# Cross-attention on one NeuronCore: causal mask added inside the vector engine's max instead of by a matmul, value products two steps behind, last head group in reversed chunk order, smaller initial lead

## The diff under test

The mask is now 512 columns wide, zero but for its last 128 columns, which hold the triangle. A diagonal unit has one matmul, and VectorE adds the mask (an offset slice of it that puts the triangle where the tile's diagonal lies) and takes the maximum in one tensor_tensor_reduce, which also writes the masked scores back to the bank. The value products run two steps behind the scores instead of one. In the last head group the chunks are taken from the longest (3) to the shortest (0). START goes from 0.08 to 0.045.

```diff
-CHUNKS = [(g, c) for g in range(NG) for c in range(NC)]
+CHUNKS = [(g, c if g < NG - 1 else NC - 1 - c) for g in range(NG) for c in range(NC)]
...
 LEAD = 0.12
-START, RAMP = 0.08, 0.5
+START, RAMP = 0.045, 0.5
+BEHIND = 2
...
-    for step in range(-1, NSTEP + 2):
+    for step in range(-1, NSTEP + BEHIND + 1):
...
-            if place == 2 and step - 2 in LAST_OF:
-                entries.append(("out", STEPS[step - 2][0]))
+            if place == 2 and step - BEHIND - 1 in LAST_OF:
+                entries.append(("out", STEPS[step - BEHIND - 1][0]))
...
-                g.affine_select(out=m.mask[:], in_=m.mask[:], compare_op=ALU.is_ge, fill=NEG, base=0,
+                g.affine_select(out=m.mask[:, CH - P:], in_=m.mask[:, CH - P:], compare_op=ALU.is_ge, fill=NEG, base=0,
                                 pattern=[[-1, P]], channel_multiplier=1).then_inc(s_one, 1)
...
-                    diag = k0 <= i * P < k0 + w
-                    last = pe.matmul(bank[:, 0:w], qs[0:STACK, g % 2, h * T + i * P:h * T + (i + 1) * P],
-                                     ks[0:STACK, g % 2, h * KT + k0:h * KT + k0 + w], start=True, stop=not diag)
-                    if diag:
-                        last = pe.matmul(bank[:, i * P - k0:w], m.identb[:], m.mask[:, 0:w - (i * P - k0)],
-                                         start=False, stop=True)
-                    return last
+                    return pe.matmul(bank[:, 0:w], qs[0:STACK, g % 2, h * T + i * P:h * T + (i + 1) * P],
+                                     ks[0:STACK, g % 2, h * KT + k0:h * KT + k0 + w], start=True, stop=True)
...
-                for n in range(NSTEP + 2):
+                for n in range(NSTEP + BEHIND + 1):
...
-                    if 1 <= n <= NSTEP:
-                        values(n - 1)
+                    if BEHIND <= n < NSTEP + BEHIND:
+                        values(n - BEHIND)
                     ring(n, 2)
...
-                    if n - 1 in LAST_OF:
-                        copy_sums(rho - 1)
+                    if n - BEHIND in LAST_OF:
+                        copy_sums(LAST_OF.index(n - BEHIND))
...
-                        v.reduce_max(mx_part[:, h * TPC + i % TPC, k0 // CH:k0 // CH + 1], bank[:, 0:w],
-                                     AX_X).then_inc(s_taken, 1)
+                        part = mx_part[:, h * TPC + i % TPC, k0 // CH:k0 // CH + 1]
+                        if k0 <= i * P < k0 + w:
+                            first = CH - P - (i * P - k0)
+                            v.tensor_tensor_reduce(out=bank[:, 0:w], in0=bank[:, 0:w], in1=m.mask[:, first:first + w],
+                                                   scale=1.0, scalar=NEG, op0=ALU.add, op1=ALU.max,
+                                                   accum_out=part).then_inc(s_taken, 1)
+                        else:
+                            v.reduce_max(part, bank[:, 0:w], AX_X).then_inc(s_taken, 1)
...
-            m.mask = sb("mask", [P, P], BF16, xa)
+            m.mask = sb("mask", [P, CH], BF16, xa)
```

## What the kernel has to compute

```python
# query: (1, 2048, 256) after layernorm; key = value = ctx: (1, 1601, 256); 16 heads of 16
q = (query @ Wq.T).reshape(B, Sq, H, dk).transpose(0, 2, 1, 3)
k = (key @ Wk.T).reshape(B, Sk, H, dk).transpose(0, 2, 1, 3)
v = (value @ Wv.T).reshape(B, Sk, H, dk).transpose(0, 2, 1, 3)
scores = einsum('bhqd,bhkd->bhqk', q, k) / sqrt(dk)
scores = where(tril(ones((Sq, Sk))), scores, -1e9)
p = softmax(scores, axis=-1)
x = einsum('bhqk,bhkd->bhqd', p, v)
return x.transpose(0, 2, 1, 3).reshape(B, Sq, D) @ Wo.T
```

## Where the time went without the edit

| what | value |
|---|---|
| median of 3 runs | 1321.49 us (1320.1 to 1325.03) |
| span of the profiled execution | 1318.4 us |
| cross-attention units, first to last maximum | 465.1 to 860.9 us |
| last result of cross-attention leaves p_ring | from 902.3 us |
| diagonal units with a mask matmul | 208 of 640 |
| share of the whole span: PE, DVE, ACT, POOL | 85%, 69%, 38%, 24% |

### Profiler output for the unedited kernel

How to read it: one execution, slowest core, us unless ns; L and a number is a source line. 1 busy time by engine, 2 the same in 40 slices (tenths; PEclk the granted TensorE clock), 3 DMA queues, 4 the chain that set the end, 5 groups by cost and what they waited for, 6 DMA issues and landing times. The chain is left out here.

```text
span 1318.4 us, 23174 instructions
## 1 busy us (share of the span) xinstructions
PE 1114.7 (85%) x8522; PEld 702.8 (53%) x8542; DVE 912.0 (69%) x1570; ACT 504.5 (38%) x664; POOL 314.5 (24%) x192
## 2 busy tenths in 40 slices
PE   4882444299999589999999999988899999999992
PEld 2451333267676223333333333325898888888882
DVE  5669999866647689888888888813765444444454
ACT  2340222146453205566666666674312111111120
POOL 3119999800004001000000000001463000000036
PEclk9896776599999859999999999999799999999997
DMA  5075766500001737006006000001394111111124
GB/s 186 1 247 196 249 222 224 191 0 0 0 0 48 153 79 88 2 2 88 1 2 78 11 2 2 1 2 64 147 417 141 48 48 48 48 48 48 48 66 144
DMA packets 59518, 111.73 MB, mean 85 GB/s; under 512 B 6013, under 2 KB 47934, under 8 KB 55998
## 3 DMA queue, kind: packets, MB, share of 16 engines
q1 hardware_dynamic: 56382, 102.46, 26.7%
q0 software_dynamic: 3072, 8.39, 2.0%
HBM read 66.40 MB, written 44.43 MB: 84 GB/s over the span
## 5 line engine op out<-in xcount | busy, mean ns | idle before, releaser
L875 DVE TENSOR_REDUCE mx_part<-p_ring 128x1 f32<-128x512 f32 (+4 forms) x640 | 333.5, 576 | 49.5 <-PE p_ring L791 31.9
L846 ACT ACTIVATE pw<-p_st 128x1024 f32<-128x1024 f32 (+4 forms) x296 | 258.1, 919 | 165.5 <-PE p_st L762 164.6
L791 PE MATMUL p_ring<-ks,qs 96*128 96x512 bf16 (+4 forms) x640 | 200.8, 355 | 21.0 <-DMA qs<-q_parts 12.4
L762 PE MATMUL p_st<-qs,ks 98*128 98x512 bf16 (+4 forms) x592 | 158.4, 355 | 1.8 <-ACT pw L846 1.1
L791 PEld LDWEIGHTS p_ring<-ks,qs 96*128 96x128 bf16 x640 | 58.8, 98 | 189.1 <-DVE mx_part L875 138.7
L779 PE MATMUL p_acc<-pw,vg 128*32 128x512 f32 (+4 forms) x1184 | 142.3, 553 | 2.5 <-POOL pw L861 2.0
L1440 ACT ACTIVATE h<-p_h 128x1024 f32<-128x1024 f32 x52 | 53.2, 1023 | 230.9 <-PE p_h L1054 230.9
L861 POOL TENSOR_SCALAR_AFFINE_SELECT pw<-pw 128x512 f32<-128x512 f32 (+1 forms) x52 | 33.0, 634 | 402.3 <-ACT pw L846 402.3
L1054 PE MATMUL p_h<-xT,w_sb 128*128 128x256 bf16 x1104 | 124.7, 273 | 1.3 <-DVE xT L1452 0.4
L1067 PE MATMUL p_y<-w_sb,xhl 128*128 x1104 | 124.3, 273 | 0.0
L1054 PEld LDWEIGHTS p_h<-xT,w_sb 128*128 x1104 | 107.1, 98 | 16.7 <-issue 4.2
(11 more groups left out here) (159 smaller groups left out, 1418.9 us busy)
## 6 DMA issues: line engine op xcount, KB each, us to landing
w_img<-whl SPq DMA_DIRECT2D x18, 1024.0 KB, 4.9
w_sb<-w_img SPq DMA_DIRECT2D x8, 2048.0 KB, 22.3
w<-in_L_ffn_routed_up SPq DMA_DIRECT2D x8, 1024.0 KB, 6.9
w<-in_L_ffn_routed_down SPq DMA_DIRECT2D x8, 1024.0 KB, 7.5
xb<-x_slots SPq DMA_DIRECT2D x26, 256.0 KB, 2.7
x_slots<-zeros SPq DMA_DIRECT2D x23, 256.0 KB, 3.3
y_slots<-ysb SPq DMA_DIRECT2D x23, 256.0 KB, 2.2
ks<-k_parts SPq DMA_DIRECT2D x24, 208.0 KB, 7.6
```

Source lines behind the costliest of these rows:

```text
L762: last = pe.matmul(p_st[0:keys[j], pair, h, off:CH], ks[:, g % 2, hh * KT + j * P:hh * KT + j * P + keys[j]], qs[:, g % 2, hh * T + c * CH ...
L791: last = pe.matmul(bank[:, 0:w], qs[0:STACK, g % 2, h * T + i * P:h * T + (i + 1) * P], ks[0:STACK, g % 2, h * KT + k0:h * KT + k0 + w], s ...
L846: a.activation(pw[0:keys[j], n % PRING, 2 * pair:2 * pair + 2, off:CH], p_st[0:keys[j], pair, :, off:CH], ACT.Exp, scale=1.0 / 4.0).then_i ...
L875: v.reduce_max(mx_part[:, h * TPC + i % TPC, k0 // CH:k0 // CH + 1], bank[:, 0:w], AX_X).then_inc(s_taken, 1)
```

## Expected

TensorE and VectorE were taken as coupled through three banks, VectorE then the tighter side. Unit stream 3 us earlier, little from START, values 2 us gain, last group +2 us: about 5 us less, 1316 us, range 1298 to 1336 us.

## On the chip

New time over old: 1.0097, so slower.

The changed kernel took 1336.13 us (median of 4 runs, 1334.93 to 1337.66) against 1322.41 us before in the same comparison: ratio 1.0097, 95% interval 1.0077 to 1.0117, so about 13 us slower. The profiled execution has a span of 1333.8 us against 1318.4 us.

The account below looks back on a forecast made before the run.

Parts of the forecast that it names:

- The term of the smaller START: Start of the main stream: begins some 3 us sooner, but little stays, as the second chunk's row entry is demanded almost at once.
- an end of the unit stream 3 us sooner: Cross-attention: VectorE's busy 351 us become 368 while its 45 us of idle time shrink to some 25.
- The way to a slower kernel: Fused operation costs 180 ns more than the maximum: VectorE carries 37 us more against 20 us idle, kernel about 1335 us.
- The fused operation on VectorE: Masked units: fused add and maximum costs the plain maximum's 683 ns plus an estimated 80 ns, 17 us over 208 units.
- What TensorE gave up: Cross-attention: mask matmuls leave TensorE, 11 us for 208 of them and perhaps 5 us more for their weight loads.
- The reversed last group: Last head group: reversed order leaves more short, latency-bound steps for the end, +2 us.
- Values two steps behind: Value products: running two steps behind hides the mask on GpSimd, 2 us.

## Review

### Why the forecast of a small gain was wrong

**The main cause.** The forecast was 1316 us, about 5 us less than before; the measured time was 1336.13 us. The kernel became about 13 us slower because START, the lead with which the maxima run ahead of the main stream at its beginning, went from 0.08 to 0.045. With START put back to 0.08 the changed kernel took as long as the kernel before (ratio 0.9999, 0.9984 to 1.0013). With START 0.045 alone the kernel before became 16 us slower (ratio 1.0121, 1.0100 to 1.0141). The trace of the changed kernel shows where the time lies: VectorE idle for 8.39 and 7.98 us before 500.16 and 536.52 us, 13.1 us less work from 490 to 550 us than before, and no loss from 600 to 650 us (43.54 against 43.10 us busy).

**The step that failed.** The term of the smaller START was sized at almost nothing: a main stream that begins some 3 us sooner, most of it given back because the row entry of the second chunk is demanded almost at once. It measured 13 us of loss. The first half of the step was right: the second chunk's first exponential began 3.6 us sooner than before (500.0 against 503.6 us). But the third chunk's began 4.5 us later (535.4 against 530.9 us). The step saw the demand, but not what follows it. The maxima of a chunk must be out four steps before its first main step, and the chunks grow. The entries up to the second chunk's row entry are 0.077 of the vector work, they are due in step 0, and START 0.045 has not put them in; START 0.08 had. Before the third chunk's first step the units need a lead of 0.089 of the vector work, and the goal that START and RAMP set gives 0.080. In both places the missing units are put in as a lump, 18 and 21 entries at once. In the second lump VectorE works alone, ScalarE stands (0.00 us of 8 from 518 to 526 us) and TensorE issues 15 matmuls. Behind each lump the count is ahead of the goal and no unit is issued for three steps, so VectorE stands, while the main stream runs on its own. The two streams take turns where they had overlapped. VectorE was busy for 55.15 of 60 us there before and had little room to catch up: its last maximum came 11.4 us later. This could have been read from the schedule's code, by counting the entries of each step; the profile of the kernel before had no row for it.

The lost work of VectorE and the lost time go together in every kernel that was measured with it. From 490 to 550 us VectorE was busy for 55.2 us before. With START 0.045 alone it was 14.4 us less, and the kernel 16 us slower; in the changed kernel 13.1 us less and 13 us slower; with the small START and entries demanded later 11.5 us less and 13 us slower; with the small START and a steeper rise 4.7 us less and 4 us slower; in the changed kernel with START 0.08 0.5 us less and not slower.

The sum of the forecast was also loose: an end of the unit stream 3 us sooner, 2 us of gain and 2 us of loss make 3 us, so 2 of the 5 us could only come from START, of which it said that little stays. The way to a slower kernel, 37 us more of work on VectorE against 20 us of idle time to win back, makes 17 us, that is 1338 us and not 1335. And VectorE's busy time from 465 to 861 us before was 349.5 us, not 351 us, which changes little.

**What tells the lead from the lumps.** With the small START but a RAMP of 1.0 instead of 0.5 (the lead grows twice as fast), which gives a lead of 0.114 where 0.089 is needed, the kernel was 4 us slower instead of 16. With the small START and row entries demanded 2 steps ahead instead of 4, which makes the lumps smaller and leaves the lead too small, it was still 13 us slower. Too small a lead therefore costs with large lumps and with smaller ones. The size of the lumps is not cleared by this: VectorE's two holes were 4.8 and 6.2 us there instead of 8.2 and 8.8 us, but TensorE's loads then waited 4.9 us for maxima that were on their way through DRAM. What each would cost without the other was not measured.

**The clock is a companion, not shown to be a cause.** From 490 to 550 us the granted clock was 0.96 before and 0.83 in the changed kernel. But the fastest kernel of the study had 0.87 in that stretch. Over the whole profiled execution the changed kernel and the same kernel with START 0.08 had the same mean granted clock, 0.918, and spans of 1333.8 and 1324.7 us. The second hole is as long as the first, though the granted clock was 0.95 in it (530 to 534 us) and 0.50 in the first (494 to 498 us). How much of the 13 to 16 us the lower clock adds, by making the main stream slower inside the first hole, was not separated from the holes.

**The fused operation on VectorE.** The step was right in sign and too dear. It was priced at 80 ns more than the plain maximum for each of 208 units, 17 us in all, with 180 ns as the way to a slower kernel. Moved alone, the mask cost VectorE 5.2 us (356.9 against 351.7 us busy from 465 to 905 us), 25 ns a unit, and the kernel was 2 us faster (ratio 0.9984, 0.9971 to 0.9997). The feared outcome of about 1335 us came out close in its number, but by luck, not by that way. The timeline of VectorE in the changed kernel shows why the read of the accumulator, which follows each fused operation, is so cheap:

```profile
486.28 0.69 DVE L874 CUSTOM_DVE_ANT_0 p_ring<-p_ring,mask 128x512 f32<-128x512 f32 x1
486.89 0.14 DVE L874 DVE_READ_ACCUMULATOR2_ANT mx_part<- 128x1 f32 x1
486.89 0.69 DVE L878 TENSOR_REDUCE mx_part<-p_ring 128x1 f32<-128x512 f32 x1
487.49 0.69 DVE L874 CUSTOM_DVE_ANT_0 p_ring<-p_ring,mask 128x512 f32<-128x512 f32 x1
```

A masked unit and a plain one take 487.49 - 486.28 = 1.21 us together. Two plain ones took 1.20 us before (five in a row took 3.07 us from the first start to the last end, each 0.68 us long, hence 0.60 us apart). The accumulator read starts together with the next maximum and runs beside it. The Trainium skill, page "VectorE: DVE Perf Modes", section "Two Vector instructions with no wait between them", says that an operation that writes out its accumulator is two instructions, the main one and a read; the trace agrees, with a read of 139 ns behind each fused operation. The columns cost about the same in both operations: from 128 to 512 columns (700 - 294) / 384 = 1.06 ns each in the fused one and (683 - 282) / 384 = 1.04 ns in the plain one, although the fused one also reads the mask and writes the bank. The same page of the Trainium skill, section "Why PSUM operands drop a tier", holds float32 operations with a PSUM operand to the basic rate, and these two rates agree with it.

**What TensorE gave up.** The prediction had 11 us of mask columns and perhaps 5 us of weight loads leave TensorE. With the mask moved alone, the busy time from 465 to 905 us fell by 11.7 us for weight loads (147.3 to 135.6) and by 4.1 us for matmuls (422.5 to 418.4), though these records overlap. Only 2 us of time followed. VectorE shows how: its idle time before the units' maxima fell from 49.5 to 41.6 us, its own 5.2 us were paid from that, and its stream of maxima was 2.6 us shorter (393.4 against 396.0 us), close to the 3 us that were forecast for it. But the forecast had 17 us paid out of 20 us of idle time, and the run shows 5.2 us out of 7.9 us.

**The reversed last group.** Forecast at +2 us for short steps at the end, it cost about 5 us: without it, with START 0.08 and all else as changed, the ratio was 0.9962 (0.9948 to 0.9977) against 0.9999 (0.9984 to 1.0013) with it. From the last maximum to the last result 43.6 us passed instead of 40.3 us. The direction was right, the forecast size less than half of the measured one.

**Values two steps behind.** Forecast at 2 us of gain. The waits of the weight loads for GpSimd's mask fell from 6.4 to 1.5 us, and the ratio went from 0.9984 (the mask moved alone) to 0.9962 (both), which is 3 us, with intervals that overlap. The direction is likely, the size is open.

Taken one after the other, the parts are: mask -2 us, second step behind -3 us, reversed group +5 us, START +13 us (1.0097 against 0.9999). They come to the measured +13 us by construction, since each is the step from one kernel to the next. They need not be the same in another order: START 0.045 cost 16 us in the kernel before.

### What to carry to other kernels

When one stream feeds another chunk by chunk and the chunks grow, the lead that is needed is set by the next chunk's size: compute the lead that each chunk needs at the step where its maxima are demanded, and compare it with the goal before making that smaller. A constant that seems to shift only the start can turn two overlapping streams into two that take turns, and the price is then, as here, about the idle time of the busiest engine in that stretch. Several parts in one change hide each other: here two small gains, one of them only likely, and two losses stood behind one number, and the best kernel was the change without START and the reversed group, 0.9962 of the time before.

### What was not expected of the hardware

The accumulator read of 139 ns behind a fused add and maximum hardly delays VectorE: it started at the same time as the next maximum (both at 486.89 us), and the fused unit cost 25 ns more than the plain one on average (5.2 us for 208 units). From 128 to 512 columns the fused operation took about as long by the column as a plain maximum (1.06 against 1.04 ns), with the masked scores written back to PSUM.
